# A bank for every tile of a recurrence, keys turned by TensorE for one context pair, and an output projection inside the scan stage

### What is the reference?

```python
# L0_xattn: one head; context of 16 x 1024 rows with 192 features
x = x + softmax(q(norm(x)) @ k(ctx).T) @ v(ctx)        # k folded into q, v applied after the mixing
# L2_attn: a complex linear recurrence over the 64 tokens of a sequence, 128 states
h[t] = lam * h[t-1] + gamma * (B @ xn[t]);  x = x + real(C @ h) + D * xn
# L3_attn: selective scan, 512 channels x 16 states, over the tokens of a sequence
s[t] = exp(dt * A) * s[t-1] + dt * u[t] * Brow[t];  y = sum(s * Crow) + Dp * u
x = x + (y * gate) @ Wo
```

### What does the change do?

Recurrence: every output tile has a PSUM bank of its own, the product with D opens each accumulation, GpSimd forms two of the four turned products of the first half, VectorE forms the other two between the drive products of the second half, and TensorE takes each turned product as it comes. Cross attention: the keys of pair 4 are not loaded; TensorE transposes them from the rows, six units through two PSUM banks, copied by ScalarE and VectorE in turn. Scan: the output projection, its additions, statistics and the first weights of the next step move into the scan stage; two of four chunks of the first four tiles are multiplied ahead of the last gate.

```diff
 def recurrence(...):
-            out = [turned[n % 2][n // 2] for n in range(4)]
+            out = [turned[n % 2][n // 2] for n in range(4)] + banks
...
-                for j in range(NT):
-                    if j % 4 == 0:
-                        pe.wait_ge(turned_back, j // 4 + 1)
-                    if j >= 4:
-                        pe.wait_ge(added, j - 3)
...
+                for j in range(4):
+                    pass_on(j)
+                pe.wait_ge(steps, FIRST_DRIVE)
+                for j in range(4, 6):
+                    pass_on(j)
+                for n in range(4):
+                    if n < BY_POOL:
+                        pe.wait_ge(turned_early, n + 1)
+                    else:
+                        pe.wait_ge(steps, FIRST_BACK + n - BY_POOL + 1)
+                    for j in range(4):
+                        ins = read(j, n)
...
+                pe.wait_ge(steps, SECOND_DRIVE)
+                for j in range(6, NT):
+                    pass_on(j)
+                for j in range(4, NT):
+                    for n in range(4):
+                        if j == 4:
+                            pe.wait_ge(steps, SECOND_BACK + n + 1)
+                        ins = read(j, n)
                     ins.then_inc(read_out, 1)
...
+                    if h == 1:
+                        for n in range(BY_POOL, 4):
+                            to, value, t = turned_back(0, n)
+                            c.link(times(to, value, t))
...
+            def on_pool(pool):
+                pool.wait_ge(scanned, 1)
+                for n in range(BY_POOL):
...
 def one_head_xattn(...):
                 for p in range(RING, PAIRS):
-                    sync.wait_ge(scored, p - RING + 1)
-                    load_keys(sync, p)
+                    if p != TURNED:
+                        sync.wait_ge(scored, p - RING + 1)
+                        load_keys(sync, p)
                     sync.wait_ge(mixed_filled, p - RING + 1)
                     load_context(sync, p)
...
+                def turn_keys():
...
+                    for u in range(PARTS):
+                        x, part = u // 3, u % 3
+                        if u >= 2:
+                            pe.wait_ge((keys_by_act, keys_by_dve)[u % 2], u // 2)
+                        if part == 2:
+                            pe.wait_ge(rest_ready, x + 1)
+                        for q in range(4):
+                            src = rest[x][:, q, :] if part == 2 else ctx[r][x][:, 4 * part + q, 0:P]
+                            ins = pe.transpose(turned_part(u)[:, q, :], src, ident[:, :])
+                        ins.then_inc(keys_turned, 1)
...
 def selective_scan(...):
+                    if m == 2:
+                        chip.load_far(sync, ahead)
...
+                for j in range(EARLY):
+                    if j % 2 == 0:
+                        pe.wait_ge(scanned, UNITS - 1 + j // 2)
+                    for c in range(2):
+                        if j == 0:
+                            pe.wait_ge(gated, c + 1)
+                        project_out(j, c)
+                pe.wait_ge(gated, C - 1)
+                pe.wait_ge(last_gated, 1)
+                for j in range(NT):
+                    for c in range(2 if j < EARLY else 0, C):
+                        ins = project_out(j, c)
+                    ins.then_inc(projected, 1)
...
+                for j in range(NT):
+                    dve.wait_ge(projected, j + 1)
+                    dve.tensor_tensor(X[:, j, :], X[:, j, :], out(j), ALU.add).then_inc(added, 1)
+                    dve.wait_ge(added, j + 1)
+                    statistics.tile(dve, j)
...
-        matmul_jobs(chip, jobs, [], stats=X, ahead=ahead,
-                    between={1 + n: first_signs(n % DC, n // DC) for n in range(4)})
```

More of the change, by code:

```diff
@@ L884, in recurrence, with turned_back @@
         def recurrence(st, turned, banks, features, act_steps, statistics, next_norm):
-            driven, steps, turned_back, read_out, added = st.sems(5)
-            out = [turned[n % 2][n // 2] for n in range(4)]
+            driven, steps, scanned, turned_early, parts_in, read_out, added = st.sems(7)
+            out = [turned[n % 2][n // 2] for n in range(4)] + banks
+            BY_POOL = 2
+            FIRST_DRIVE, SECOND_DRIVE, FIRST_BACK, SECOND_BACK = 4, 12, 12, 18
+            def turned_back(h, n):
+                value, t = ((0, ph.cos), (1, ph.minus_sin), (1, ph.minus_cos), (0, ph.minus_sin))[n]
+                return back[n][:, halves(h)], state[value][:, halves(h)], t
             def on_pe(pe):
@@ L897, in on_pe, with pass_on, read @@
                             features.turn_rest(pe)
-                chip.wait_far(pe)
-                for j in range(NT):
-                    if j % 4 == 0:
-                        pe.wait_ge(turned_back, j // 4 + 1)
-                    if j >= 4:
-                        pe.wait_ge(added, j - 3)
-                    for n, C in enumerate((Cre, Cre, Cim, Cim)):
-                        pe.matmul(out[j % 4][:, 0:D], back[n][:, tile(j)], C[:, :], start=(n == 0), stop=False)
-                    for k in range(DC):
-                        ins = pe.matmul(out[j % 4][:, tile(k)], xnT[:, k, tile(j)], Dd[:, k, :], start=False,
-                                        stop=(k == DC - 1))
+                pe.wait_ge(parts_in, 16 * 3)
+                def pass_on(j):
+                    for k in range(DC):
+                        pe.matmul(out[j][:, tile(k)], xnT[:, k, tile(j)], Dd[:, k, :], start=(k == 0), stop=False)
+                def read(j, n):
+                    return pe.matmul(out[j][:, 0:D], back[n][:, tile(j)], (Cre, Cre, Cim, Cim)[n][:, :], start=False, stop=(n == 3))
+                for j in range(4):
[10 more added lines that the diff above has]
+                        ins = read(j, n)
+                        if n == 3:
+                            ins.then_inc(read_out, 1)
+                pe.wait_ge(steps, SECOND_DRIVE)
[6 more added lines that the diff above has]
+                        ins = read(j, n)
                     ins.then_inc(read_out, 1)
@@ L935, in on_dve @@
                                                       ALU.mult, ALU.add))
[L936 to L941, removed]
+                    if h == 0:
+                        dve.sem_inc(scanned, 1)
+                for n in range(4):
+                    to, value, t = turned_back(1, n)
+                    c.link(times(to, value, t))
                 for j in range(NT):
                     dve.wait_ge(read_out, j + 1)
-                    dve.tensor_tensor(X[:, j, :], X[:, j, :], out[j % 4][:, 0:D], ALU.add).then_inc(added, 1)
+                    dve.tensor_tensor(X[:, j, :], X[:, j, :], out[j][:, 0:D], ALU.add).then_inc(added, 1)
                     dve.wait_ge(added, j + 1)
                     statistics.tile(dve, j)
+            def on_pool(pool):
+                pool.wait_ge(scanned, 1)
+                for n in range(BY_POOL):
+                    to, value, t = turned_back(0, n)
+                    pool.tensor_tensor(by_batch(to), by_batch(value), t[:, 0:S].unsqueeze(1).broadcast_to([P, B // 2, S]), ALU.mult
+                                       ).then_inc(turned_early, 1)
             def on_sync(sync):
+                for to, source in ((Cre[:, :], w["C_re"]), (Cim[:, :], w["C_im"]), (Dd[:, :, :], w["D"])):
+                    sync.dma_start(to, source).then_inc(parts_in, 16)
                 sync.wait_ge(driven, 4)
@@ L952, in on_sync @@
                 chip.wait_far(sync)
-            return {"pe": on_pe, "dve": on_dve, "sync": on_sync, "idle": banks[3]}
+            return {"pe": on_pe, "dve": on_dve, "sync": on_sync, "pool": on_pool, "idle": turned[0][0]}
         normed_jobs(chip, X, xn, xnT, ident, [],
-                    loads=[(Cre[:, :], w["C_re"]), (Cim[:, :], w["C_im"]), (Dd[:, :, :], w["D"])],
                     then={"act": decays}, stats=X, own=recurrence)
@@ L2282, in one_head_xattn @@
     PAIRS, RING = NT, 4
+    TURNED, PARTS = 4, 6
     with ExitStack() as es:
@@ L2344, in one_head_xattn @@
             (ones_ready, scored, max_ready, shift_ready, exp_done, turned, turned_copied, mixed_filled, inverse_ready,
-             mixed_ready, mixed_turned, mixed_copied, y_filled, added) = st.sems(14)
+             mixed_ready, mixed_turned, mixed_copied, y_filled, added, keys_turned, keys_by_act, keys_by_dve, rest_ready) = st.sems(18)
             statistics = Statistics(chip, st, X, ahead=True)
@@ L2361, in _, with keys_part, turned_part, keep_keys @@
                 chip.wait_far(sync)
+            rest = [st.sbuf(P, 4, 2 * C1) for _ in range(2)]
+            def keys_part(u):
+                r, x, part = TURNED % RING, u // 3, u % 3
+                return ct1[r][x][:, :] if part == 2 else ct0[r][x][:, halves(part)]
+            def turned_part(u):
+                return acc_t[:, 4 * (u % 2):4 * (u % 2) + 4, :]
+            def keep_keys(eng, units, kept):
```

(54 more changed lines are left out.)

### What does the profiler show before the change?

One profiled execution on the slowest core, in us unless ns is written; L12 is line 12 of the kernel. 1 busy time (PEld: TensorE's weight loads), 2 busy tenths in 40 slices (PEclk: granted clock), 3 DMA queues, 4 the chain that ended last, 5 costly groups with the idle time before them and its releaser, 6 DMA issues. The chain is left out here.

```text
span 2643.2 us, 47115 instructions
## 1 busy us (share of the span) xinstructions
PE 2495.8 (94%) x18340; PEld 1932.1 (73%) x18340; DVE 1458.3 (55%) x2420; ACT 1005.5 (38%) x2177; POOL 679.6 (26%) x711
## 2 busy tenths in 40 slices
PE   7889998999999898999999998997999999989999
PEld 4676994666666657967888887894888888467778
DVE  4574225777777743025555556425555555589982
ACT  2252224666666431333222221223222222677731
POOL 2102003001100011013334431203433434057833
PEclk9989998999999999999999999999999999999999
DMA  9353872111110103962212112464121210022210
GB/s 312 123 165 130 299 273 80 45 37 33 33 49 17 54 1 138 327 205 64 72 49 73 61 49 102 153 229 124 61 70 51 73 61 25 27 80 81 86 38 16
DMA packets 98808, 262.25 MB, mean 99 GB/s; under 512 B 19139, under 2 KB 45734, under 8 KB 91062
## 3 DMA queue, kind: packets, MB, share of 16 engines
q1 hardware_dynamic: 86662, 241.84, 27.8%
q0 software_dynamic: 3840, 10.49, 1.3%
q10 hardware_dynamic: 8112, 7.21, 0.8%
HBM read 237.31 MB, written 22.19 MB: 98 GB/s over the span
## 5 line engine op out<-in xcount | busy, mean ns | idle before, releaser
L2685 POOL TENSOR_TENSOR buf<-buf 128x512 f32<-128x512 f32 x128 | 160.0, 1270 | 473.8 <-ACT buf L2831 473.6
L2862 DVE TENSOR_REDUCE buf<-acc 128x256 f32<-128x1024 f32 x128 | 150.8, 1220 | 215.0 <-PE acc L2716 209.8
L2749 PE MATMUL acc<-buf 128*128 128x256 f32 x1024 | 257.0, 384 | 0.0
L2710 PE MATMUL acc<-buf 128*128 128x256 f32 x1024 | 236.6, 384 | 3.2 <-PEq L98 2.3
L2826 ACT COPY buf<-acc 128x256 f32<-128x256 f32 x64 | 23.8, 372 | 532.9 <-PE acc L2731 532.9
L2710 PEld LDWEIGHTS acc<-buf 128*128 128x128 f32 x1024 | 189.4, 190 | 36.6 <-issue 11.8
L2749 PEld LDWEIGHTS acc<-buf 128*128 128x128 f32 x1024 | 180.8, 190 | 33.4 <-issue 15.9
L3227 ACT ACTIVATE buf<-acc,buf 128x512 f32<-128x512 f32 x256 | 172.6, 686 | 75.7 <-DVE buf L3259 75.7
L3259 DVE TENSOR_REDUCE buf<-acc 128x1 f32<-128x512 f32 x256 | 159.0, 684 | 53.6 <-PE acc L3140 53.6
L2875 DVE TENSOR_TENSOR buf<-acc,buf 128x1024 f32<-128x1024 f32 x128 | 150.8, 1220 | 67.8 <-ACT buf L2826 67.8
L3152 PEld LDWEIGHTS acc<-identity,buf 128*128 128x128 f32 x1024 | 114.4, 141 | 82.9 <-issue 78.5
(11 more groups left out here) (506 smaller groups left out, 4768.4 us busy)
## 6 DMA issues: line engine op xcount, KB each, us to landing
buf<-in_L_ffn_W SPq DMA_DIRECT2D x52, 1024.0 KB, 7.0
buf<-in_ctx SPq DMA_DIRECT2D x48, 768.0 KB, 4.5
buf<-in_ctxT SPq DMA_DIRECT2D x64, 512.0 KB, 4.0
buf<-in_L_ffn_w SPq DMA_DIRECT2D x36, 704.0 KB, 5.7
buf<-state_rows SPq DMA_DIRECT2D x32, 512.0 KB, 3.6
buf<-in_ctxT SPq DMA_DIRECT2D x96, 128.0 KB, 4.2
buf<-in_L_ffn_w SPq DMA_DIRECT2D x18, 640.0 KB, 6.4
buf<-in_ctxT SPq DMA_DIRECT2D x32, 256.0 KB, 5.4
```

The lines of the kernel that those rows point to most:

```text
L2685: pool.tensor_tensor(quarters[:, 2 * n:2 * n + 2, :], t[:, 4 * n:4 * n + 2, :], t[:, 4 * n + 2:4 * n + 4, :], ALU.add).then_inc(adding, 1)
L2710: pe.matmul(acc_s[:, n, :], ct0[x][:, tile(key_tile(n))], q0[:, b, 4 * y:4 * y + 4, :], start=(n % 2 == 0), stop=False)
L2749: pe.matmul(acc_m[:, 0:ROWS], ctx[x][:, key_tile(n), 0:P], probsT[y][:, n, :], start=(n == 0), stop=(n == KT - 1))
L2862: dve.tensor_reduce(most_of[n][:, :], acc_s[:, 4 * n:4 * n + 4, :].rearrange("p k r -> p r k"), AX.X, ALU.max).then_inc(part_most, 1)
```

### What were the times without the change?

| | |
|---|---|
| median of three runs | 2647.35 us (2646.22 to 2647.95) |
| profiled execution, own time | 2645.0 us |
| profiled execution, span | 2643.2 us |
| granted TensorE clock, mean | 0.984 |
| PE busy | 2495.8 us (94%) |
| DVE busy | 1458.3 us (55%) |
| ACT busy | 1005.5 us (38%) |
| POOL busy | 679.6 us (26%) |

### What did the forecast say?

Loads were taken to bound the cross attention, TensorE to hold up the recurrence and to spend 15.66 us on the projection. Gains of 2.5, 5.2 and 3.8 us, 11.5 together, gave 2636 us, between 2631 and 2643.

### Did it help?

The kernel now needs 0.59% less time.

In five runs beside each other the kernel took 2630.92 us after the change (2625.74 to 2633.38) and 2646.22 us before it (2644.64 to 2647.95). The ratio is 0.9941, with a 95% interval of 0.9929 to 0.9953: 15.6 us less, between 12.4 and 18.8. The profiled execution after took 2629.55 us, its span is 2627.7 us.

The account below looks back on a forecast made before the run.

Parts of the forecast that it names:

- the cross attention: Cross attention: not loading pair 4's keys and transposing them on TensorE was to gain 2.5 us.
- the recurrence: Recurrence: two products given to GpSimd and a bank for every tile were to gain 5.2 us.
- the projection: Scan: moving 16 of 64 output projection instructions, 3.9 us, ahead was taken to gain 3.8 us.
- VectorE's turning: Recurrence: giving two products to GpSimd was to bring its end from 1641.0 to about 1639.6 us.
- the three waits: Cross attention: TensorE's waits for keys before the scores of pairs 5, 6 and 7, 7.95 us together, were to vanish.
- the turning: Cross attention: 24 transposes before pair 4's scores, 3.3 us, estimated at 5 to 5.5 with waits for copies.
- The feared way to be slower: Early weights delay a scan load some 7 us, other gains fail, only 3.8 us remain: about 2655.5 us; slower, chance 0.03.
- the sign products: Scan: these were to stay hidden behind TensorE; no size of their own was given.

### Why was the prediction right or wrong?

The main cause of the measured 15.6 us (12.4 to 18.8) is that three stages end earlier, each of which sets the start of what follows: between the trace of the kernel before and the first one after, 5.56 us in the cross attention, 5.38 in the recurrence and 5.26 at the projection, less 0.69 between them. The forecast was right in direction and in where each part acts, and put the sum at 11.5 us. Its range ended at 2631 us and the time was 2630.92. Of the 5.1 us between the forecast of 2636 and this, 1.1 came from the kernel before, which took 2647.35 us when the forecast was made and 2646.22 beside the changed one; the rest is, by the traces, mostly two terms that were too small, the projection by 1.46 us and the cross attention by 3.06, less the 0.69.

The recurrence was right: forecast 5.2 us, measured 5.38. The step was that GpSimd takes over two products and that a PSUM bank for every tile leaves VectorE's own work as the limit. VectorE's turning was to end at 1639.6 us, counted in the trace before; it ended at 1635.19 in a stage that began 4.37 us earlier, so at 1639.56 by that count. The eight tiles took 8.01 us, as VectorE's work alone. What the forecast didn't see is why TensorE had been late: it idled 5.17 us, ran its next 3.7 us at a granted clock of 0.50 and kept that delay to the end. In another execution of the kernel before, the low stretch was shorter (0.61, then 1.00) and the stage took 35.45 us instead of 36.64; after the change it took 31.25 to 31.27 in all seven traces. So about 1.2 of the 5.38 us are the clock's delay in that one execution, and the close match is to that extent luck. Which part of the recurrence's change gains how much was read from these lines and not tested by a run of its own.

The projection is the step that failed for a reason that the runs show. The step was: 16 of 64 instructions move into the time of the last gate (VectorE's last product of the scan), 15.66 us over 64 gives 3.9 us, take 3.8. It measured 5.26. The mean of 15.66 us mixed two clocks. Before, TensorE idled 3.49 us ahead of the projection, and the next 3.7 us ran at a granted clock of 0.56; mostly the lower of TensorE's two levels, 1.2 GHz, against 2.4. With work moved into that idle time the clock stayed at 1.00. With the whole projection put back behind the last gate, still without a barrier, the clock of its first 3.7 us was 0.60 and it took 15.74 us; with zero products in the gap instead, it took 14.03 us at 1.00 and its end came 1.67 us earlier. In the changed kernel the end came another 3.46 us earlier. So 3.46 us is the moved work, 1.67 the clock, and 0.15 is left for the barrier, 5.28 together. The Trainium skill says in "TensorE: Matmul & The Clock Gate", section "What's actually happening", that the slow clock is the default and activity releases it; the trace agrees, 0.56 behind the idle time and 1.00 with it filled.

In the cross attention the forecast was 2.5 us: the three waits of 7.95 us are won, the turning's 5 to 5.5 are paid. Between the first two traces it was 5.56. The step that failed there was to pay the turning (the 24 transposes and their copies) in full: the forecast counted the waits before pairs 5, 6 and 7 and not the 2.07 us that TensorE had waited before pair 4, whose scores had begun at 54.39 us. The turning started at 52.64, within that wait, and took 4.80 us, so that the scores of pair 4 began only 3.05 us later. From them to the scores of pair 7 it then took 8.56 us less. With the keys of pair 4, 1.57 MB, loaded all the same but not read, the scores of pair 7 began at 90.31 us instead of 80.96 and 81.94 on the same chip, and at 89.52 with all keys loaded and none turned: the saved load makes the gain.

But this part's size isn't settled. Behind the start of the turning no load is waited for any more: it took 27.64 or 27.65 us to the scores of pair 7 in all five traces with the keys turned and not loaded (52.64 to 80.28 in the first, 57.02 to 84.67 in the latest), whereas the kernel with loaded keys follows its loads. What is gained is the distance of the two, and it moves with the execution: 5.56, 4.69 and 2.91 us at the stage's end in three pairs of traces, 7.6 and 8.6 us between further traces on one chip, and 5.40 between the means of four traces with and five without the load. Timed, this part alone gave a ratio of 0.9993 (0.9977 to 1.0008), and the changed kernel with and without it took 2634.23 and 2635.45 us on one chip, medians 1.2 us apart. That later stages give the gain back was not seen: in that last pair the distance in the traces was 2.91 us at the stage's end and 2.9 at the kernel's, and the unchanged steps behind the stage took 1508.1 us in the mean with the keys loaded and 1508.4 with them turned. The recurrence and the projection without it gave 8.5 us (5.8 to 11.1) on one chip and 13.0 (9.8 to 15.9) on another, and the 10.64 of the traces lies in both intervals. So some 10.6 us of the outcome are borne out by two timings; the rest, 1 to 6 us, is the cross attention and the scatter of the executions, which the timings don't part. The low end of the range left no room for that scatter: the changed kernel's own five runs lie 7.6 us apart.

The feared way to be slower didn't come: the scan was not held up by the weights loaded ahead (the distance grew by 0.50 us up to the last gate), the sign products of the next step ran between the tiles on VectorE while TensorE worked without a gap, and with the keys of pair 4 turned no later load was waited for.

### What carries over to other kernels?

Before you price work by its mean duration, look at the granted clock of its first microseconds: a mean taken behind an idle stretch can hold a restart at the lower clock (here 1.7 of 15.7 us), and filling that stretch then wins it back on top of the work that is moved. When a stage is bound by loads, count every wait that a removed load ends, the one before its own use too; it is worth at most the distance to the next bound, and work put in its place cost here only what did not fit into those waits. When one part's gain is a few microseconds, read it at its stage's end in several executions before crediting it to the total.

### What did the runs show of the hardware?

The clock doesn't always fall in the idle time itself. With the whole projection behind the gate, TensorE idled 3.26 us, its first 0.7 us afterwards ran at 1.00 and only then at 0.53 and 0.50:

```profile
2524.80:2525.50 0.70, 0.70 (x3) 0.65 (x4) 0.00 (x0) 0.00 (x0) 0.00 (x0) 1.00 0.00 0
2525.50:2526.50 1.00, 1.00 (x4) 0.79 (x4) 0.00 (x0) 0.00 (x0) 0.00 (x0) 0.53 0.08 16
2526.50:2527.50 1.00, 1.00 (x4) 0.81 (x3) 0.00 (x0) 0.00 (x0) 0.00 (x0) 0.50 0.00 0
```

And waits of like length end differently from one execution to the next: the changed kernel waited 3.26 us for the keys of pair 3 in one and the eight products behind the wait took 1.94 us, 3.17 us in another and they took 3.68. A wait for a load can thus cost its length and a slow restart behind it; the stretch from 44 to 60 us ran at 1.00 in the first and at 0.79 in the second.
